# Node rows expanded in products of 192 columns, with VectorE adding up their three parts

## The diff under test

`expand` now multiplies the one-hot matrix by all three parts of a window's rows at once: a product has 192 columns instead of 64, and 14 products stand where 42 stood. The parts land side by side in PSUM, in two banks (`wide_ps`) used in turn, two windows at a time (`STEPS`, already there, is `((0, 2), (2, 4), (4, 6), (6, 7))`). VectorE adds the three parts up with one reduction per step into `a_ps`, of which there is now one instead of three. TensorE may fill a bank again only after the reduction two steps earlier, and a group's first reduction follows the split of the group before. Apart from that, attribute tiles go two to a product: 128 columns instead of 64, 3 products per piece instead of 6.

```diff
-        a_ps, sums = several(max(home) + 1, o.psum, "a_ps", [P, CH, D]), pair(o.psum, "sums", [P, 512])
+        a_ps, wide_ps, sums = o.psum("a_ps", [P, CH, D]), pair(o.psum, "wide_ps", [P, 512]), pair(o.psum, "sums", [P, 512])
+        ns, row_cols = len(STEPS), PARTS * D
...
-                for t in range(ET):
-                    pe.matmul(rows_ps[:, t, :], attr_t[to][:, t // 2, :], k.edge_attr_w[:, t % 2, :], start=(t == 0), stop=False, skip_group_check=True)
+                for i in range(ET // 2):
+                    pe.matmul(rows_ps[:, 2 * i:2 * i + 2, :], attr_t[to][:, i, :], k.edge_attr_w[:], start=(i == 0), stop=False, skip_group_check=True)
...
-                pe.wait_ge(third_made, number + 1 - since[j] + NG + 1)
-                for u in range(GU):
-                    for v in range(2):
-                        for i in range(PARTS):
-                            mm = pe.matmul(a_ps[at][:, u, :], hot_t[at][:, v, u * P:(u + 1) * P], k.parts[:, 2 * (GU * j + u) + v, i, :],
-                                           start=(v == 0 and i == 0), stop=(v == 1 and i == PARTS - 1))
-                mm.then_inc(expanded, 1)
+                for s, (u0, u1) in enumerate(STEPS):
+
+                    pe.wait_ge(joined, ns * number + s + 1)
+                    for u in range(u0, u1):
+                        for v in range(2):
+                            mm = pe.matmul(wide_ps[s % 2][:, (u - u0) * row_cols:(u - u0 + 1) * row_cols], hot_t[at][:, v, u * P:(u + 1) * P],
+                                           k.parts[:, 2 * (GU * j + u) + v].rearrange("p i d -> p (i d)"), start=(v == 0), stop=(v == 1))
+                    mm.then_inc(expanded, 1)
...
             def add_edges(b, g):
-                number, at = NG * b + g, home[g]
+                number = NG * b + g
+
+                dve.wait_ge(third_made, number + NG + 1)
+                for s, (u0, u1) in enumerate(STEPS):
+                    dve.wait_ge(expanded, ns * (number + NG) + s + 1)
+                    of = wide_ps[s % 2][:, 0:(u1 - u0) * row_cols].rearrange("p (u i d) -> p u d i", u=u1 - u0, i=PARTS)
+                    dve.tensor_reduce(a_ps[:, u0:u1, :], of, AX, ALU.add).then_inc(joined, 1)
                 dve.wait_ge(edges_landed[g], 16 * (b + 1))
-                dve.wait_ge(expanded, number + 1 + NG)
-                dve.tensor_tensor(a_ps[at][:, 0:GU, :], a_ps[at][:, 0:GU, :], edges[g][:], ALU.add).then_inc(totaled, 1)
+                dve.wait_ge(joined, ns * (number + 1) + 2)
+                dve.tensor_tensor(a_ps[:, 0:GU, :], a_ps[:, 0:GU, :], edges[g][:], ALU.add).then_inc(totaled, 1)
```

More of the change, by code:

```diff
@@ L1250, in sum_edges @@
         turned, attr_ready, hot_b_made, product, rows_ready, index_made = o.sems("turned", "attr_ready", "hot_b_made", "product", "rows_ready", "index_made")
-        split, a_first, a_second, src_ready, rest_landed, nodes_kept = o.sems("split", "a_first", "a_second", "src_ready", "rest_landed", "nodes_kept")
+        split, a_first, a_second, src_ready, rest_landed, nodes_kept, joined = o.sems("split", "a_first", "a_second", "src_ready", "rest_landed", "nodes_kept", "joined")
         hot_t_made, expanded, totaled, first_made, left_made, second_made, third_made, summed, added = o.sems(
@@ L1392, in _ @@
         def _(pe):
-            pe.sem_inc(expanded, NG)
+            pe.sem_inc(expanded, ns * NG)
             pe.sem_inc(summed, 2 * NG)
@@ L1489, in first_part @@
                 act.wait_ge(summed, 2 * (number + 1 - since[g] + NG))
-                act.activation(parts[at][:, :, 0, 0:D], a_ps[at][:, 0:GU, :], ACT.Relu).then_inc(first_made, 1)
+                act.activation(parts[at][:, :, 0, 0:D], a_ps[:, 0:GU, :], ACT.Relu).then_inc(first_made, 1)
             def second_part(b, g):
@@ L1494, in second_part @@
                 act.wait_ge(left_made, NG * b + g + 1)
-                act.copy(parts[at][:, :, 1, 0:D], a_ps[at][:, 0:GU, :]).then_inc(second_made, 1)
+                act.copy(parts[at][:, :, 1, 0:D], a_ps[:, 0:GU, :]).then_inc(second_made, 1)
             def split_first(i):
@@ L1543, in _ @@
             dve.sem_inc(added, 2)
+            dve.sem_inc(joined, 2)
             def make_hot_b(b, n, j):
@@ L1570, in make_hot_t @@
                 dve.wait_ge(row_landed[g], 16 * (b + 1))
-                dve.wait_ge(expanded, number + 1 - since[g] + NG)
+                dve.wait_ge(expanded, ns * (number + 1 - since[g] + NG))
                 for v in range(2):
@@ L1585, in rest_of_first @@
                 dve.wait_ge(first_made, NG * b + g + 1)
-                dve.scalar_tensor_tensor(a_ps[at][:, 0:GU, :], a_ps[at][:, 0:GU, :], 0.0, parts[at][:, :, 0, 0:D], ALU.max, ALU.subtract).then_inc(left_made, 1)
+                dve.scalar_tensor_tensor(a_ps[:, 0:GU, :], a_ps[:, 0:GU, :], 0.0, parts[at][:, :, 0, 0:D], ALU.max, ALU.subtract).then_inc(left_made, 1)
             def make_hot(b, h, g):
@@ L1598, in third_part @@
                 dve.wait_ge(second_made, NG * b + g + 1)
-                dve.tensor_tensor(parts[at][:, :, 2, 0:D], a_ps[at][:, 0:GU, :], parts[at][:, :, 1, 0:D], ALU.subtract).then_inc(third_made, 1)
+                dve.tensor_tensor(parts[at][:, :, 2, 0:D], a_ps[:, 0:GU, :], parts[at][:, :, 1, 0:D], ALU.subtract).then_inc(third_made, 1)
             def add_sums(b, g):
```

## The program it belongs to

```python
h = relu(layernorm(x))
inp = concatenate([h[src], h[dst], edge_attr_64], axis=-1)     # 200000 x 192
msg = relu(inp @ W1 + b1) @ W2 + b2
sums = segment_sum(msg, src, 12500)
x = x + sums / maximum(counts, 1)[:, None]
```

## Where the time went without the edit

| | before |
|---|---|
| median of 3 runs | 6504.94 us (6490.62 to 6523.1) |
| profiled execution | 6477.49 us, span 6475.4 us |
| PE, PEld busy in the span | 4503.5 us (70%), 4080.3 us (63%) |
| DVE busy | 3810.3 us (59%) |
| ACT, POOL busy | 1898.8 us (29%), 2870.4 us (44%) |
| DMA | 557.42 MB, mean 86 GB/s |

### One profiled run, no edit

The page is one execution under the profiler, slowest core; times in us unless marked ns, Lnnn a source line. Parts: engine busy times, 40 slices in busy tenths (PEclk is TensorE's granted clock), DMA queues, the critical chain, the costliest instruction groups (busy, mean ns, idle before and its releaser), DMA issues. The chain is left out here.

```text
span 6475.4 us, 172900 instructions
## 1 busy us (share of the span) xinstructions
PE 4503.5 (70%) x64703; PEld 4080.3 (63%) x64703; DVE 3810.3 (59%) x6782; ACT 1898.8 (29%) x4426; POOL 2870.4 (44%) x2760
## 2 busy tenths in 40 slices
PE   4888888877888887456666666666666666666666
PEld 3777777766777777356555555555556555555556
DVE  7888888886666665544444444444445444444446
ACT  3554444544444444311111111111111111111112
POOL 2665555644444444344434434434444443444341
PEclk8999999998999999666776766767667676766668
DMA  4333333324333333333333333333333333333332
GB/s 86 78 77 73 72 75 73 75 68 126 87 86 86 85 85 73 88 91 91 91 91 90 91 88 91 93 91 93 89 92 93 89 90 89 92 87 91 88 86 61
DMA packets 481208, 557.42 MB, mean 86 GB/s; under 512 B 180610, under 2 KB 437873, under 8 KB 480870
## 3 DMA queue, kind: packets, MB, share of 16 engines
q1 hardware_dynamic: 395782, 451.91, 26.9%
q0 software_dynamic: 84032, 103.47, 7.1%
q10 hardware_dynamic: 1266, 0.31, 0.0%
HBM read 478.48 MB, written 76.90 MB: 86 GB/s over the span
## 5 line engine op out<-in xcount | busy, mean ns | idle before, releaser
L1385 POOL DMA_INDIRECT sorted_edges<-edge_rows,edge_index x1566 | 1532.2, 978 | 2213.4 <-ACT edge_rows L1483 1688.5
L969 POOL DMA_INDIRECT conv_got<-parts_table,conv_index x1060 | 1226.8, 1157 | 888.5 <-PE conv_sums L1010 269.1
L1446 PE MATMUL edge_sums<-edge_parts,edge_hot 128*128 128x64 bf16 (+1 forms) x15582 | 881.9, 218 | 928.6 <-issue 665.5
L1446 PEld LDWEIGHTS edge_sums<-edge_parts,edge_hot 128*128 128x128 bf16 x15582 | 731.6, 114 | 1051.5 <-issue 801.0
L1581 DVE TENSOR_TENSOR edge_a_ps<-edge_a_ps,edge_edges 128x448 f32<-128x448 f32 x371 | 234.1, 631 | 1920.3 <-PE edge_a_ps L1431 999.1
L993 PE MATMUL conv_rows_ps<-parts,conv_hot_t 128*128 128x192 bf16 x8268 | 1096.9, 254 | 377.0 <-ACT conv_rows L1079 212.5
L1079 ACT CAST conv_rows<-conv_rows_ps 128x384 bf16<-128x384 f32 x2226 | 999.4, 459 | 1154.0 <-PE conv_rows_ps L993 930.4
L1010 PE MATMUL conv_sums<-conv_rows,conv_hot_d 128*128 128x193 bf16 (+1 forms) x8268 | 1092.1, 253 | 1.2 <-DMA conv_got<-parts_table,conv_index 0.7
L993 PEld LDWEIGHTS conv_rows_ps<-parts,conv_hot_t 128*128 128x128 bf16 x8268 | 698.1, 100 | 493.6 <-ACT conv_rows L1079 257.3
L1431 PE MATMUL edge_a_ps<-parts,edge_hot_t 128*128 128x64 bf16 x15582 | 777.2, 219 | 289.5 <-issue 277.9
L1431 PEld LDWEIGHTS edge_a_ps<-parts,edge_hot_t 128*128 128x128 bf16 x15582 | 701.0, 116 | 350.0 <-issue 337.4
(11 more groups left out here) (189 smaller groups left out, 4338.0 us busy)
## 6 DMA issues: line engine op xcount, KB each, us to landing
edge_slot_row<-slot_rows SPq DMA_DIRECT2D x371, 224.0 KB
edge_edges<-sorted_edges SPq DMA_DIRECT2D x371, 224.0 KB
conv_slot_row<-slot_rows SPq DMA_DIRECT2D x424, 192.0 KB
conv_slot_row<-slot_rows SPq DMA_DIRECT2D x318, 160.0 KB
edge_dst_row<-dst_rows SPq DMA_DIRECT2D x261, 192.0 KB
edge_attr<-in_edge_attr SPq DMA_DIRECT2D x260, 192.0 KB
sorted_edges<-edge_rows,edge_index POOLq DMA_INDIRECT x1566
conv_got<-parts_table,conv_index POOLq DMA_INDIRECT x1060
```

What stands on the lines that cost most here:

```text
L969: pool.indirect_dma_start(got[g][:, f, 0:PARTS * D], None, k.parts_table, bass.IndirectOffsetOnAxis(ap=index[h][:, g, at:at + 1], axis=0)) ...
L1385: pool.indirect_dma_start(k.sorted, bass.IndirectOffsetOnAxis(ap=index[h][0:used, at:at + 1], axis=0), rows[j][0:used, t, :], None).then_i ...
L1446: mm = pe.matmul(to[:, 0:n], hot[at][:, u, v * P:(v + 1) * P], parts[at][:, u, i, 0:n], start=(i == 0), stop=(i == PARTS - 1), skip_group_ ...
```

## Expected

VectorE was taken to set the edge stage's pace, no engine being always busy. A price of 1.5 us after hiding, less 1.1 and 0.25 us relief, gave +0.15 us times 371 groups: 6505 plus about 55, 6560 us, range 6250 to 6850.

## Measured

New time over old: 0.9548, so faster.

The changed kernel takes 6205.47 us (median of 9 runs, 6177.19 to 6219.9) against 6493.66 us for the kernel before (median of 10 runs, timed beside it): a ratio of 0.9548, 95% interval 0.9527 to 0.9569.

The account below looks back on a forecast made before the run.

Parts of the forecast that it names:

- The price of the reductions: Edge stage: four VectorE reductions a group, an estimated 1.9 us, with some 0.3 us of TensorE waiting: 2.2 us a group.
- the waits between the steps: Edge stage: TensorE's third and fourth expansion steps wait for the first and second reductions, some 0.3 us more a group.
- What of it hides: Edge stage: reductions hide where VectorE waits for a transfer, 14 of 41 groups, leaving about 1.5 of 2.2 us a group.
- The relief of TensorE: Edge stage: less TensorE work and shorter gaps, about 1.1 us a group, plus 0.25 us for a shorter wait.
- cheaper expansion products: Edge stage expansion on TensorE: 14 products of 192 columns take 1.9 us a group instead of 2.1 us.
- the pairing of the attributes: Attribute products on TensorE, 1.25 us a group: half the instructions may save 0.4 us.
- shorter gaps: TensorE's idle gaps in the edge stage: two thirds fewer expansion instructions shorten them by perhaps 0.5 us a group.
- a shorter wait: Edge stage: a further 0.25 us a group taken off for a shorter wait, beyond the 1.1 us of relief.
- The way to the other side: Edge stage: fewer TensorE instructions remove expansion waits, reductions fill transfer waits, near 6300 us; faster by over 0.5% given 0.34.

## Looking back

### Why the prediction was wrong

**The main cause.** The kernel became 288 us faster because TensorE has 28 products fewer to issue in each group, and not because the expansion takes less time (887 us busy against 777 us before). While GpSimd runs its six scatters for a piece, TensorE nearly stands still; with fewer products, its work for a group is issued before that. With the changed kernel's order and reductions, but 42 products of 64 columns a group in place of 14 of 192, the time was 6534.8 us; with 14, and the attributes unpaired, 6134.8 us on the same chip: 400 us, 1.08 us a group. That the scatters cause the standstills was shown by leaving out five of six: VectorE's waits for the expansion fell from 215.6 to 7.2 us in 400 us, and a group took 4.7 us. How the shorter issue becomes the shorter time is read from the traces: before, VectorE waited for the expansion until more than 1 us past its recorded end in 122 of 371 groups, and ScalarE and the next scatters queued behind it, in groups of 10 to 18 us in the mean; after, it did so in 8 of 371, and scatters follow each other every 10 us. With 42 products put back it was 164 of 371.

**The price of the reductions: right, but not where it was paid.** I sized them at 1.9 us a group, and 2.2 us with the waits between the steps. The reductions take 1.93 us, and with only one scatter in six the change costs some 2.3 us a group.

**What of it hides: the term that failed.** I left 1.5 us of the 2.2 us on the path, since a third of the groups waited for transfers. At equal numbers of TensorE products, reductions, steps and the single buffer cost 264.4 us, 0.71 us a group (6270.3 us for the kernel before with only the attributes paired, 6534.8 us for the changed kernel with 42 products of 64 columns a group). Two thirds hide. The reductions take 731.5 us there, and VectorE's idle time before them is 568 us shorter, 1194.0 against 1762.2 us: they fill time in which it had waited for TensorE. The waits were longer and of another kind than I took them for: 124.7 us in 400 us that the profile puts down to "remote" are waits for TensorE's expansion, whose signal came up to 6.4 us behind its recorded end. I read them as transfers, which no change to TensorE could shorten.

**The relief of TensorE: near in size, wrong in kind.** I expected 0.2 us from cheaper expansion products, 0.4 us from the pairing of the attributes, 0.5 us from shorter gaps and 0.25 us from a shorter wait. The expansion's products became dearer. I had set the 0.133 us of a product in the convolutions against the 2.1 us of an expansion in the edge stage, and these were measured at different granted clocks: 0.94 and 0.97 in two stretches of the convolutions, 0.69 in the edge stage. The pairing alone brought 50 us, 0.13 us a group. The relief came from the number of products: the wide expansion with its reductions, without the pairing, gained 185.1 us, 0.50 us a group, although it carries the price of 0.71 us, so it relieved the path by about 1.2 us, if the two add up. I had 1.35 us of relief against 1.5 us of price; it was about 1.2 to 1.3 us against 0.7. That the relief came out near its forecast is luck in part: its largest term was a guess, and another was of the wrong sign.

**The way to the other side was the right one in the main.** It said that the wait for the expansion comes from TensorE's gaps in issue, that fewer instructions remove it and that the reductions fill the waits for transfers, and it gave about 6300 us. The kernel took 6205 us. There were no waits for transfers to fill; all of it was the expansion.

**What stays open.** Why TensorE stands still while scatters run isn't shown: leaving them out removes GpSimd's work and their traffic together. A late supply of TensorE's instructions isn't seen: in 400 us of the kernel before, full of standstills, the trace has no packet of an instruction queue. What part of the time without most scatters is owed to the higher clock was not separated either, nor whether weight loads or products count, since each product has its load. The Trainium skill, "SBUF — State Buffer", section "Who interferes with whom", says of the ports of this memory that a DMA never contends with a compute engine. Here TensorE falls from 17.8 products per us to 1.3 in a run of scatters and holds 22.7 without most of them; no run shows whether a port is the way.

### What to carry to other kernels

When an engine with plenty to do shows gaps that the profile puts down to nothing, find out what runs on the other engines in those gaps, and leave that out once: it tells whether the gaps belong to the engine or to a neighbour. If work comes in bursts that hold an engine up, the number of instructions it must issue between two bursts can matter more than their time, and a dearer way with fewer instructions can win. The same change lost some 2.3 us a group where most of the bursts' work was left out, so such a gain has to be measured in the place where it is meant to act.

### What the runs showed of the hardware

TensorE nearly stops from about 3 to 8 us after the start of a run of six GpSimd scatters of 128 rows of 256 bytes (1.3 to 5.1 products per us in the kernel before, its waits for VectorE included, and 17.8 in the first us of the run), and the signal of its work comes up to 6.4 us after the end that the profile records. With one scatter in six it starts 22.7 products per us, and its mean granted clock over the whole program is 0.95, against 0.81 for the kernel before on the same chip. With the five of six left out, the kernel before took 4,513 us where it took 6,320 us.

A product of 192 columns does not cost less time than three of 64: 887.0/5194 = 0.171 us each in this stage against 3 x 0.050 us (777.2/15582), at granted clocks of 0.75 and 0.69 in 400 us of it. With one scatter in six it is 683.4/5194 = 0.132 us (clock 0.91) against 3 x 0.035 us (541.8/15582, clock 0.97). The 0.133 us of the convolutions (1096.9/8268) were measured at a clock of 0.94 and 0.97.
